# Two modulation groups moved out of the second attention's loop, MLPs' first blocks interleaved, fewer filler matmuls

## The edit

The products of L2_SCALE1 and L2_SCALE2 go to the end of MLP l0m, in place of ten filler matmuls, into matrices loaded during that MLP; their row sums go to the start of l1a, between fillers. L3_SCALE and L3_SHIFT go into l2a's loop, steps 2 and 10 with sums in 4 and 12; their matrices have one buffer there, so that the second load waits for the first product, and both are issued ahead of l2m's weight blocks. In l1a's loop a filler is left out where the step also weighs values or the step before had a job. In both MLPs the two first blocks of the first product are computed side by side as the k-tiles arrive. Four fillers ahead of l0m's sums go.

```diff
         if is1:
-            wmod = S.room(R, "wmod", [P, 2, NK, C], 0)
-            GROUPS = (L2_SCALE1, L2_SCALE2, L3_SCALE, L3_SHIFT)
+            rows = S.room(R, "rows", [P, 2, C], 0)
+            GROUPS = (L2_SCALE1, L2_SCALE2)
...
+        if is2:
+            wmod = S.sb("wmod", [P, 1, NK, C])
+            GROUPS = (L3_SCALE, L3_SHIFT)
...
-        MOD_AT = (26,) if is0 else (15, 18, 31, 34) if is1 else ()
+        MOD_AT = (26,) if is0 else () if is1 else (2, 10)
...
-                    modulation_weights()
                     sp.dma_start(pre[:], D["l2a_w"]).then_inc(R.l2a_in, 16)
                 else:
+                    modulation_weights()
                     sp.dma_start(pre[0][:, 1], D["l2m_w"][1]).then_inc(R.l2m_in, 16)
                     sp.wait_ge(proj_done, len(MADE))
                     sp.dma_start(pre[0][:, 0], D["l2m_w"][0]).then_inc(pre_in, 16)
...
-                    if is1:
+                    if is1 and not busy:
                         warm(m)
...
                 if is1:
-                    norm.tensor_all(pe)          # 12 fillers, then the turns
+                    norm.tensor_warm(pe, 3)
+                    for n in range(2):
+                        pe.wait_ge(mod_rows, n + 1)
+                        modulation_sums(pe, R.pick, rows[:, n], psO[0][:, n * NK:(n + 1) * NK]).then_inc(mod_sum, 1)
+                    norm.tensor_warm(pe, 5)
+                    for k in range(NK):
+                        norm.tensor_turn(pe, k)
...
-                    if is1 and m is None:
+                    if is1 and m is None and not todo:
                         warm(0)
...
-                        transposes(m)
+                        transposes(m, m % 4 == CL or len(before) > 0)
...
     (mlp, TensorE: first product)
+                    for k in range(NK):
+                        pe.wait_ge(norm.hi_done, k + 1)
+                        high(0, k)
+                        if k > 0:
+                            high(1, k - 1)
+                    high(1, NK - 1)
+                    for k in range(NK):
+                        pe.wait_ge(*norm.ready(k))
+                        mm = low(0, k)
+                    for k in range(NK):
+                        last = low(1, k)
...
-                for _ in () if swiglu else range(10):
-                    pe.matmul(psG[0][:], R.identr[:], hTh[:, 0, :], start=True, stop=True)
+                if not swiglu:
+                    pe.wait_ge(mod_read, 4)
+                    pe.wait_ge(R.l1_wmod_in, 4 * 16)
+                    for n, g in enumerate((L2_SCALE1, L2_SCALE2)):
+                        modulation_products(pe, R.c32, g, R.l1_wmod[n][:], psM[n])
```

More of the change, by code:

```diff
@@ L597, in attention @@
             farv = S.sb("farv", [P, NT, P])
-            wmod = S.room(R, "wmod", [P, 2, NK, C], 0)
-            shift = S.sb("shift", [P, NK])
-            GROUPS = (L2_SCALE1, L2_SCALE2, L3_SCALE, L3_SHIFT)
+            rows = S.room(R, "rows", [P, 2, C], 0)
+            mod_rows, mod_sum, mod_done = (S.sem(n) for n in ("mod_rows", "mod_sum", "mod_done"))
+            GROUPS = (L2_SCALE1, L2_SCALE2)
         if is0:
@@ L608, in attention @@
             R.mod_ps = psA
-        if not is2:
+        if is2:
+            wmod = S.sb("wmod", [P, 1, NK, C])
+            shift = S.sb("shift", [P, NK])
+            GROUPS = (L3_SCALE, L3_SHIFT)
+        if not is1:
             NSLOT = wmod.shape[1]
@@ L951, in latent_and_queries @@
                     mm.then_inc(proj_done, 1)
+                    pe.wait_ge(mod_done, 2)
                     product(banks[2], 0, 256, 1, lambda w, k: w3(w, 0, C, k)[:, 0:256]).then_inc(proj_done, 1)
@@ L1131, in warm, with transposes @@
                     pe.matmul(psT[m % 2][:, PARTS * P:2 * PARTS * P], R.identr[:], wh[:, 0:PARTS * P], start=True, stop=True)
-                def transposes(m):
+                def transposes(m, busy):
                     if m >= 2:
                         pe.wait_ge(*pT_by(m - 2))
-                    if is1:
+                    if is1 and not busy:
                         warm(m)
@@ L1234, in _ @@
                     freed[0], freed[1] = q_k, q_k
-                for n, todo, _, m in steps():
+                for n, todo, before, m in steps():
                     if n + AHEAD < NTILE:
                         scores(n + AHEAD)
-                    if is1 and m is None:
+                    if is1 and m is None and not todo:
                         warm(0)
@@ L1384, in _ @@
                 if is1:
+                    for n in range(2):
+                        act.activation(rows[:, n, :], R.mod_ps[n][:], ACT.Copy).then_inc(mod_rows, 1)
                     act.activation(early[:], R.zero[:], ACT.Exp)
@@ L1702, in _ @@
                     norm.vector_rows(v)
+                    for n in range(2):
+                        v.wait_ge(mod_sum, 2)
+                        modulation_bias(v, R, GROUPS[n], psO[0][:, n * NK:(n + 1) * NK]).then_inc(mod_done, 1)
                     norm.vector_split(v)
@@ L2005, in _, with first_products, high, low @@
                     load(blk)
+                    if not swiglu and blk == 3:
+                        sp.wait_ge(mod_mm, 2)
+                        for n, g in enumerate((L2_SCALE1, L2_SCALE2)):
+                            sp.dma_start(R.l1_wmod[n][:], D["wmod"][g]).then_inc(R.l1_wmod_in, 16)
             @block.tensor
             def _(pe):
+                def first_products():
+                    def high(m, k):
+                        for w in (wh, wl):
+                            pe.matmul(psG[m][:, 0:N], mat(w, 0, 0, k, BLK)[:, m * P:(m + 1) * P], hTh[:, k, 0:N],
+                                      start=(k == 0 and w is wh), stop=False)
+                    def low(m, k):
+                        return pe.matmul(psG[m][:, 0:N], mat(wh, 0, 0, k, BLK)[:, m * P:(m + 1) * P], hTl[:, k, 0:N],
+                                         start=False, stop=(k == NK - 1))
+                    for k in range(NK):
[9 more added lines that the diff above has]
+                        last = low(1, k)
+                    return last
                 def up(s):
@@ L2018, in up @@
                             if s == m == i == 0:
[L2019 to L2022, removed]
+                                mm = first_products()
+                            for k in () if s == i == 0 else range(NK):
                                 for j, (l, r) in enumerate(passes(wh, wl, hTh, hTl)):
@@ L2025, in up @@
                                                    start=(k == 0 and j == 0), stop=(k == NK - 1 and j == 2))
-                        mm.then_inc(up_mm, 1)
+                        if s == 0 and m == 0 and not swiglu:
+                            mm.then_inc(up_mm, 2)
+                        elif s > 0 or swiglu:
+                            mm.then_inc(up_mm, 1)
                 def down(s):
@@ L2043, in _ @@
                 if not swiglu:
-                    norm.tensor_warm(pe, 4)
                     for n in range(2):
@@ L2150, in _ @@
                             v.wait_ge(mod_sum, 3 + n)
-                            modulation_bias(v, R, GROUPS[2 + n], psM[n])
+                            modulation_bias(v, R, GROUPS[2 + n], psM[n]).then_inc(mod_read, 1)
                 if not swiglu:
```

## The computation

```python
ada = (silu(cond) @ Wada.T + bada)                        # layer 0: attention, then GELU MLP
x = x + attn(ln(x) * (scale1 + 1) + shift1) * gamma1
x = x + (gelu((ln(x) * (scale2 + 1) + shift2) @ Wfc1.T + bfc1) @ Wfc2.T + bfc2) * gamma2
scale, shift = t_emb @ W_ada.T + b_ada                    # layer 1: windowed attention, 16 heads of 32
x = x + local_attn(ln(x) * (1 + scale) + shift) @ Wo.T
h = rms(x) * (ln1_w * (1 + t @ ln1_tw.T))                 # layer 2: attention, 8 heads of 64 ...   L2_SCALE1
x = x + attn(h) @ Wo.T
h = rms(x) * (ln2_w * (1 + t @ ln2_tw.T))                 # ... and a SwiGLU MLP                    L2_SCALE2
x = x + (silu(h @ Wg.T) * (h @ Wu.T)) @ Wd.T
scale, shift = split(silu(emb) @ emb_W + emb_b)           # layer 3: eight experts      L3_SCALE, L3_SHIFT
x = x + silu(ln(experts(x)) * (1 + scale) + shift) @ out_W + out_b
```

## Baseline

| what | us |
|---|---|
| median of 3 runs (lowest to highest) | 554.33 (552.23 to 591.76) |
| the profiled execution, and its span on the slowest core | 553.53, span 551.7 |
| TensorE, VectorE, ScalarE busy over the span | 503.1, 352.1, 305.9 |
| l1a's loop, first half, 300 to 340: TensorE, VectorE, ScalarE busy | 38.28, 29.50, 32.43 |
| l1a's loop, second half, 340 to 380: the same | 38.11, 29.12, 32.69 |
| l2a, 395 to 440: the same | 36.93, 32.61, 24.56 |
| granted clock of TensorE in these three stretches | 1.00, 1.00, 0.89 |
| l2a: TensorE's scores for tile 3 (step 2) end | 398.6 |
| l2a: VectorE begins its first copy of l2m's first weight block (step 4) | 405.17 |

### One profiled run, no edit

One profiled execution on the slowest core, in us unless ns is written; L12 is line 12 of the kernel. 1 busy time (PEld: TensorE's weight loads), 2 busy tenths in 40 slices (PEclk: granted clock), 3 DMA queues, 4 the chain that ended last, 5 costly groups with the idle time before them and its releaser, 6 DMA issues. The chain is left out here.

```text
span 551.7 us, 10498 instructions; the slowest of 8 cores (545.0 to 551.7 us)
## 1 busy us (share of the span) xinstructions
PE 503.1 (91%) x3736; PEld 413.4 (75%) x3736; DVE 352.1 (64%) x1053; ACT 305.9 (55%) x720; POOL 137.0 (25%) x142
## 2 busy tenths in 40 slices
PE   7896989988998999999989999999778999999896
PEld 5695878756775588888868877778557779999685
DVE  3675686589667434534377776875679567686564
ACT  1445987778852633333035788985466354654351
POOL 0002583564110121731402430000043002121050
PEclk9898999999999999999999999999969999999999
DMA  8593000604201923320050062000600086450001
GB/s 225 184 227 118 1 2 1 231 20 146 85 2 27 328 76 118 112 77 0 0 193 1 2 230 97 1 2 2 227 3 1 1 315 227 156 219 1 20 2 38
DMA packets 9604, 51.29 MB, mean 93 GB/s; under 512 B 2256, under 2 KB 3152, under 8 KB 5456
## 3 DMA queue, kind: packets, MB, share of 16 engines
q1 hardware_dynamic: 9264, 50.60, 26.8%
q10 hardware_dynamic: 288, 0.02, 0.0%
HBM read 50.09 MB, written 0.52 MB: 92 GB/s over the span
## 5 line engine op out<-in xcount | busy, mean ns | idle before, releaser
L1358 ACT ACTIVATE l0a_prob<-l0a_prob,l0a_nmin 128x512 f32<-128x512 f32 x64 | 46.0, 720 | 9.6 <-DVE l0a_nmin L1570 9.5
L1570 DVE CUSTOM_DVE_ANT_0 l0a_prob<-l0a_psS,l0a_mask 128x512 f32<-128x512 f32 x64 | 42.6, 685 | 1.6 <-issue 1.6
L1141 PE MATMUL l0a_psT<-res_ident,l0a_prob 128*128 128x128 f32 x256 | 39.5, 276 | 0.9 <-ACT l0a_PT L1367 0.8
L2178 POOL TENSOR_TENSOR l0m_hidl<-l0m_hid,l0m_hidh 128x512 fp32r<-128x512 f32 x16 | 20.8, 1300 | 73.8 <-DVE l0m_hidh L2141 73.8
L2119 DVE TENSOR_TENSOR res_l0m_wl<-res_l0m_stage,res_l0m_wh 128x1024 fp32r<-128x1024 f32 x14 | 18.9, 1352 | 31.7 <-ACT res_l0m_wh L2079 31.7
L1141 PEld LDWEIGHTS l0a_psT<-res_ident,l0a_prob 128*128 128x128 f32 x256 | 30.3, 141 | 8.9 <-ACT l0a_PT L1367 2.9
L2024 PE MATMUL l2m_psG<-res_hTh,res_l2m_wh 128*128 128x256 f32 x124 | 34.7, 280 | 0.0
L1367 ACT ACTIVATE l0a_PT<-l0a_psT 128x512 f32<-128x512 f32 x48 | 28.4, 591 | 11.5 <-PE l0a_psT L1141 11.2
L2024 PE MATMUL l2m_psG<-res_hTh,res_l2m_wl 128*128 128x256 f32 x124 | 34.6, 279 | 0.0
L2024 PE MATMUL l2m_psG<-res_hTl,res_l2m_wh 128*128 128x256 f32 x124 | 34.6, 279 | 0.0
L2119 DVE TENSOR_TENSOR res_l2m_wl<-res_l2m_stage,res_l2m_wh 128x1024 fp32r<-128x1024 f32 x21 | 25.4, 1246 | 10.5 <-ACT res_l2m_wh L2079 10.4
(11 more groups left out here) (510 smaller groups left out, 1573.0 us busy)
## 6 DMA issues: line engine op xcount, KB each, us to landing
res_l2m_stage<-in_l2m_w SPq DMA_DIRECT2D x8, 1536.0 KB, 6.4
res_l0m_stage<-in_l0m_w SPq DMA_DIRECT2D x8, 1024.0 KB, 5.1
l1a_wmod<-in_wmod SPq DMA_DIRECT2D x4, 1024.0 KB, 7.0
res_l_raw<-in_l_w SPq DMA_DIRECT2D x1, 3072.0 KB, 16.4
res_l_raw<-in_l1a_w SPq DMA_DIRECT2D x1, 2432.0 KB, 16.3
res_l_raw<-in_l2a_w SPq DMA_DIRECT2D x1, 2304.0 KB, 12.6
cond_w<-in_wmod SPq DMA_DIRECT2D x2, 1024.0 KB, 11.9
l0a_wmod<-in_wmod SPq DMA_DIRECT2D x2, 1024.0 KB, 12.8
```

Of the source, the lines that this page charges most:

```text
L1141: mm = pe.transpose(psT[m % 2][:, c * P:(c + 1) * P], prob[:, m % NP, k0:k0 + P], R.ident[:])
L1358: act.activation(p, p, ACT.Exp, bias=nmin[:, n % NP:n % NP + 1], scale=-1.0, accum_out=ssum[:, n:n + 1]).then_inc(exp_done, 1)
L1570: v.tensor_tensor_reduce(prob[:, n % NP, 0:W], psS[n % NS][:, 0:W], other, -L.scale, BIG, ALU.add, ALU.min, nmin[:, n % NP:n % NP + 1]).th ...
L2178: pool.tensor_tensor(hidl[:, s % 2, m, :], hid[:, m, :], f32(hidh[:, s % 2, m, :]), ALU.subtract).then_inc(hl_done, 1)
```

## Measured

The kernel now needs 1.2% more time.

The changed kernel takes 559.78 us (median of 4 runs, 558.99 to 567.66) against 553.55 us for the kernel before: 1.22% slower, the ratio 1.0122 with an interval of 1.0097 to 1.0146. The forecast was 552 us, in a range of 545 to 558. The profiled execution took 559.66 us, with a span of 557.9 us on its slowest core.

What follows compares the result with a forecast made beforehand. The prediction took TensorE's order of work to set the second attention's pace, with ScalarE close behind. Its terms, -7 - 2 + 0.5 + 7 + 0.5, gave about -1 us on 553.5: 552 us, between 545 and 558.

Steps and rivals of the forecast that it cites:

- The loop of the second attention: Second attention's loop: taking out four modulation groups and about thirty fillers saves only about 7 us, ScalarE then setting the pace.
- The wait for the weights: Third attention, step 4: VectorE stands still some 7 us for the next MLP's first weights, landing near 412.5 us.
- The work of the L3 groups there: Third attention: matmuls of the two L3 groups cost about 0.5 us more, the first falling in an idle stretch.
- The MLPs' first blocks side by side: MLPs' first products: computing two blocks side by side fills waits of 1.3 and 1.0 us for k-tiles, saving about 2 us.
- The sums at the start of the second attention: Start of the second attention: the sums moved there lengthen it by perhaps 0.5 us.
- strongest case for a slower time: Second attention's loop, already bound by ScalarE, gives back only 3 us; the stall keeps the granted clock low longer: 559 us.

## Afterwards

### Why the prediction was wrong

The main cause of the slower time is the wait that the prediction had named but made too small. In the third attention VectorE stands still 9.9 us, until the next MLP's first weight block has landed. This block was issued behind the second L3 matrix, and that one behind the wait for the first L3 product. With the first block issued ahead of the second L3 matrix, and all else of the change kept, the kernel took 548.97 us instead of 559.78, and the stretch of the third attention from its first scores to the next MLP 50.70 us instead of 60.95. With the weight blocks held back in the kernel before, and nothing else changed, it went from 553.5 to 566.34 us.

Point by point:

- **The loop of the second attention, forecast -7 us for groups and fillers: near in size, for another reason.** It lost 6.55 us (88.83 to 82.28). The groups' slots were worth 7.2 us by the starts of the scores, and 6.3 came back when they alone left the loop. The 37 fillers gave about 0.3 us more. The prediction held that little was to be had from them because the loop would then run at ScalarE's pace. What the runs show is the clock of TensorE, which fell to 0.91 of full speed in the loop's first half without them; on the one core where it stayed at 1.00 the loop took 80.79 us, 8.0 less than before. That ScalarE sets the pace, busy 33.80 of 40 us there, is not shown.
- **The wait for the weights, forecast +7 us: right in mechanism, too small; this is the step that failed.** The prediction had the first L3 product end 11.8 us into the stage, and it did (393.31 - 381.48). From there it gave 12.9 us until the block has landed, at 400 GB/s, about the rate of slices in which weight blocks ran alone; it took 15.9 us (409.25 - 393.31), at 320 GB/s over the three transfers. The wait became 9.9 us. TensorE stopped with VectorE, and stood still for 7.23 us. Its granted clock was 0.50, 1.2 GHz, from before the wait until 416 us. The stage lost 10.3 us to the wait and what hung on it, 3.3 more than forecast.
- **The work of the L3 groups there, forecast +0.5 us: about 2.0.** Without the wait, the stage still takes 50.70 us instead of 48.73; which part of the groups' work this is was not separated.
- **The MLPs' first blocks side by side, forecast -2 us: -1.4, and the first MLP gave its part back.** From first product to first down product the MLPs lost 0.91 and 0.47 us. But in the first one the four fillers ahead of the sums went as well; its start became 0.96 us longer (0.76 to the first turn, 0.20 from there to the first product), which the sum did not hold. With the four fillers put back the part to the first turn took the old 5.49 us again in the median, though 7.05 to 7.10 on three cores of eight.
- **The sums at the start of the second attention, forecast +0.5 us: +1.4**, on the stretch before its first turn. On the two cores whose granted clock stayed at 1.00 there it was +0.75 (6.90 and 6.91 us instead of 6.16).

The wait is the largest miss, but not the only one. The forecast sum was -1 us, and with the measured 10.3 for the wait alone it is about +2, or 556 us, still inside the range. The other misses went the same way: 1.5 us for the L3 groups' work, 1.6 for the first MLP's start and the side-by-side blocks together, 0.9 for the sums, 0.5 for the loop, and 0.8 in the last stage. The prediction's strongest case for a slower time gave 559 us, near the measured one, but chiefly by a loop that ScalarE would bind and that gives back only 3 us. This did not happen, so that the number is near by luck; its other half, a clock that stays low for longer during the stall, did happen. The range was too narrow for a sum of two large terms of opposite sign, -7 and +7, of which one was sized from a rate that the queue did not keep.

On the clock: TensorE was busy 1.81 of the 4 us from 392 to 396 us, had the granted clock of 0.50 from 396 us on, and kept it through its wait for VectorE to 416 us. The Trainium skill, "TensorE: Matmul & The Clock Gate", section "What's actually happening", says that the array runs at 1.2 GHz by default and after being idle, and that activity releases it to 2.4 GHz; the 0.50 here agrees. On the queue: the Trainium skill, "DMA: Bandwidth & Descriptors", section "Queues, rings and completion order", says that SyncE and ScalarE each own one queue row, and that each DMA engine consumes the descriptors of a ring in order. The traces agree with it: the three transfers landed in the order of issue, the block issued last, at 394.22 us, at 409.2, after 4.2 MB in all. It cost VectorE no wait when only the first L3 matrix had been issued ahead of it.

The last stage took 0.8 us longer than before in the changed kernel, and 0.7 and 1.0 in two of the three kernels with the changed queue, but not in the one with all fillers back. The time lies in ScalarE's wait for a small transfer (`l_ob`) at the stage's start: 0.6 to 1.0 us on six of eight cores in the kernel before, 1.2 to 2.0 on all eight in the changed one. Why it lands later stays open, as nothing of the change touches it.

### What to carry to other kernels

Before a wait or a transfer is put into a queue that issues in program order, list what stands behind it there and which engine waits for that first; a transfer that is due early goes ahead of one that only has a buffer to wait for. A wait of one engine in a software pipeline is to be priced with what follows: here the stage lost 0.4 us (10.3 for 9.9) to 1.6 us (10.9 for 9.3) more than the wait itself. Work taken out of a loop pays as long as the engine that carries it sets the pace: four groups of products gave 6.3 us here. Fillers taken out can cost the clock, and then buy little: 37 of them gave 0.3 us in the median, and 1.8 on the one core whose clock stayed up.

### What the runs showed that was not expected

In the loop of the second attention (l1a) the granted clock fell to half although TensorE was hardly ever idle for long: between 320 and 324 us of the changed kernel (core 4) it was busy all 4.00 us at 0.50, after a stretch from 312 to 316 us in which it was busy 3.02 of 4 us. Core 3 of the same execution was busy only 2.72 us from 312 to 316 and kept 1.00, so this stretch alone does not explain the fall. With all fillers the clock was 1.00 from 300 to 340 us. And the start of the first MLP (l0m) has two lengths: with the fillers ahead of the sums seven cores of eight took 5.47 to 5.49 us in the kernel before and one, the slowest, 7.14; in the changed kernel without them the eight cores spread from 5.21 to 8.02 us.
